# First batches in a written-out order side by side, and the weights' low parts made by accumulating DMAs

**Profiler page.** How to read it: one execution, slowest core, us unless ns; L and a number is a source line. 1 busy time by engine, 2 the same in 40 slices (tenths; PEclk the granted TensorE clock), 3 DMA queues, 4 the chain that set the end, 5 groups by cost and what they waited for, 6 DMA issues and landing times.

```text
span 351.7 us, 6779 instructions
## 1 busy us (share of the span) xinstructions
PE 264.5 (75%) x1615; PEld 220.0 (63%) x1615; DVE 198.7 (57%) x899; ACT 179.1 (51%) x436; POOL 183.4 (52%) x203
## 2 busy tenths in 40 slices
PE   0438373698996999699969969987999999996000
PEld 0125151577785888488749857766888888885000
DVE  3646979784663387347435723652334455459763
ACT  2277444454654366364544544443555655555362
POOL 6082547247467656755763765456433333334673
PEclk9999999999999699989969999999999999999555
DMA  5998001211221121113112211322233100091225
GB/s 132 306 350 242 31 31 47 53 46 41 61 55 45 40 73 43 38 48 84 33 38 55 61 47 38 86 76 71 74 86 79 42 23 22 24 390 44 90 60 149
DMA packets 27971, 29.48 MB, mean 84 GB/s; under 512 B 4538, under 2 KB 21148, under 8 KB 27936
## 3 DMA queue, kind: packets, MB, share of 16 engines
q1 hardware_dynamic: 22672, 20.00, 19.7%
q0 software_dynamic: 4544, 8.93, 7.7%
q10 hardware_dynamic: 720, 0.13, 0.2%
HBM read 17.49 MB, written 12.01 MB: 84 GB/s over the span
## 4 chain that ended last, share of the span: by engine, by line
PE 56%; DVE 14%; ACT 11%; another core or an unknown queue 8%; DMA 4%; issue 3%; POOL 2%; ACTq 1%; DVEq 0%; POOLq 0%
PE bank L1313 13%; PE bank L1264 9%; PE bank L1266 8%; PE bank L1265 8%; PE bank L1297 8%; DMA sb_w_raw<-in_L_ffn_w 3%; ACT sb_row L504 2%; PE bank L1259 2%; PE bank L1217 2%; PE bank L1210 2%; ACT sb_w_raw L595 2%; DVE sb_rs L1119 2%; PE bank L1201 1%; ACT sb_w_raw L577 1%
## 5 line engine op out<-in xcount | busy, mean ns | idle before, releaser
L398 POOL DMA_INDIRECT pair_rows<-sb_y_rows,sb_y_pair x71 | 70.5, 993 | 96.2 <-ACT sb_y_rows L589 80.1
L387 POOL DMA_INDIRECT expert_rows<-sb_row,sb_place x64 | 65.7, 1027 | 36.7 <-DVE sb_place L807 18.6
L1054 DVE TENSOR_TENSOR sb_w_raw<-bank,sb_w_raw 128x512 f32<-128x512 f32 x71 | 49.0, 690 | 46.4 <-PE bank L1266 31.9
L1313 PE MATMUL bank<-sb_w_raw,sb_gatedT 128*128 x568 | 75.0, 275 | 0.0
L1313 PEld LDWEIGHTS bank<-sb_w_raw,sb_gatedT 128*128 128x128 f32 x568 | 69.0, 192 | 0.1
L1264 PE MATMUL bank<-sb_w_parts,sb_x_hi 128*128 x142 | 64.8, 456 | 1.5 <-ACT sb_w_raw L577 0.7
L582 ACT ACTIVATE sb_gatedT<-bank 128x512 f32<-128x512 f32 x71 | 42.5, 599 | 45.0 <-PE bank L1297 26.9
L1047 DVE TENSOR_TENSOR sb_x_lo<-bank,sb_x_hi 128x128 fp32r<-128x128 f32 x71 | 20.5, 289 | 71.5 <-ACT sb_x_hi L572 63.4
L1266 PE MATMUL bank<-sb_w_parts,sb_x_hi 128*128 x142 | 57.8, 407 | 0.0
L1265 PE MATMUL bank<-sb_w_parts,sb_x_lo 128*128 x142 | 57.7, 406 | 0.0
L577 ACT ACTIVATE sb_w_raw<-bank 128x512 f32<-128x512 f32 x71 | 42.7, 601 | 17.4 <-PE bank L1266 16.0
(11 more groups left out here) (155 smaller groups left out, 366.4 us busy)
## 6 DMA issues: line engine op xcount, KB each, us to landing
sb_taken_rows<-expert_rows SPq DMA_DIRECT2D x71, 65.0 KB
sb_w_raw<-in_L_ffn_w SPq DMA_DIRECT2D x2, 2048.0 KB, 13.0
sb_w_raw<-pair_rows SPq DMA_DIRECT2D x2, 1024.0 KB, 6.1
out_dram<-sb_x SPq DMA_DIRECT2D x3, 512.0 KB, 3.2
pair_rows<-sb_y_rows,sb_y_pair POOLq DMA_INDIRECT x71
sb_x<-in_L_attn_x SPq DMA_DIRECT2D x4, 256.0 KB, 7.9
expert_rows<-sb_row,sb_place POOLq DMA_INDIRECT x64
sb_w_raw<-pair_rows SPq DMA_DIRECT2D x2, 512.0 KB, 3.5
```

The lines of the kernel that those rows point to most:

```text
L387: pool.indirect_dma_start(expert_rows[:, :], bass.IndirectOffsetOnAxis(ap=place[b % 2][:, k, j:j + 1], axis=0), row[b % 2][:, j, :], None) ...
L398: pool.indirect_dma_start(pair_rows[:, :], bass.IndirectOffsetOnAxis(ap=y_pair[group % 2][:, t % PAIRS:t % PAIRS + 1], axis=0), y_rows[slo ...
L1054: dve.tensor_tensor(gated[t % 2][:], p_l2[:], silu[t % 2][:], ALU.mult).then_inc(c["gated"], 1)
L1313: last = pe.matmul(p_y[t % 2][:, 0:D], gatedT[t % 2][:, n * P:(n + 1) * P], wo.rearrange("p o d -> p (o d)"), start=(n == 0), stop=(n == F ...
```

**Timings so far.**

| what | before |
|---|---|
| median of 3 runs | 351.8 us (350.19 to 352.12) |
| the profiled execution's own time | 353.44 us |
| its span | 351.7 us |
| busy: PE / DVE / ACT / POOL | 264.5 / 198.7 / 179.1 / 183.4 us |
| mean granted TensorE clock | 0.938 of full speed |

**Computes.**

```python
def step(state, h_t):                 # the recurrent layer, over the 512 tokens
    state = state * decay + h_t
    return (state, state)
inp = mix * xn + (1.0 - mix) * shifted
h = relu(einsum('bsd,ed->bse', inp, W_in) + b_in)
x = x + layernorm(einsum('bsd,ed->bse', scan(step, h), W_out) + b_out)   # xn = layernorm(x)

xn = layernorm(x)                     # the expert layer
weights, selected = top_k(xn @ gate_kernel, 2)      # 8 experts
y = (silu(xn @ w0[e]) * (xn @ w1[e])) @ wo[e]       # w0, w1: 8 x 128 x 512, wo: 8 x 512 x 128
x = x + layernorm(softmax(weights)-weighted sum of the two y)
```

**Change tried.** The rounds before the first tile are no longer walked by slots. Each engine has a written-out list of the steps of batches 0 to 3 (and of batch 4's first normalisation), with two buffers for each intermediate tile, so that two or three batches are under way together. `w_parts` becomes two tiles, `w_hi` and `w_lo`. ScalarE rounds a split of the weights into `w_hi` and then writes its negative into `w_lo`; GpSimd issues one accumulating DMA per matrix that adds the raw weights to `w_lo`. The subtractions on GpSimd and VectorE are gone. GpSimd sends the rows of batches 0 and 1 after both of these DMAs. The table of Sqrt is asked for at the start, and batch 2 is loaded ahead of w0.

```diff
-ROUNDS = range(-4, PHASES - 1)
+ROUNDS = range(PHASES - 1)
-        w_parts = sb("w_parts", [P, 2 * W_CHUNKS, 2, D], F32R)
+        w_hi = sb("w_hi", [P, 2 * W_CHUNKS, D], F32R)
+        w_lo = sb("w_lo", [P, 2 * W_CHUNKS, D], F32R)
-        early = sb("early", [P, 6 * S])
+        early = sb("early", [P, 12 * S])
...
-        def subtract_hi(eng, first, size):
-            span = slice(first, first + size)
-            return eng.tensor_tensor(w_parts[:, span, 1, :], w_raw_chunks[:, span],
-                                     w_parts[:, span, 0, :].bitcast(F32), ALU.subtract)
...
@block.gpsimd
-                if k == -4 and s == 4:
-                    for n in range(W_SPLITS // 2):
-                        pool.wait_ge(s_w_hi, n + 1)
-                        first, size = w_split(n)
-                        subtract_hi(pool, first, size // 2)
-                        subtract_hi(pool, first + size // 2, size // 2).then_inc(s_w0_lo, 1)
...
+            for n, w in enumerate((w0_in, w1_in)):
+                pool.wait_ge(s_minus_hi, (n + 1) * W_SPLITS // 2)
+                pool.dma_start(
+                    w_lo[:, n * W_CHUNKS:(n + 1) * W_CHUNKS].rearrange("p c d -> p (c d)"),
+                    w_raw[:, n * WCOLS:(n + 1) * WCOLS], accum_op=ALU.add,
+                    max_dma_last_dim=2048 * 4).then_inc(s_w_lo[n], 16)
+            for b in (0, 1):
+                for n in range(K * G):
+                    send_row(b, n)
...
@block.scalar
+            act.activation(unused[:], eps[:], ACT.Sqrt)
...
-               act.activation(w_parts[:, first:first + size, 0, :],
-                               w_raw_chunks[:, first:first + size],
+                act.activation(w_hi[:, first:first + size], w_raw_chunks[:, first:first + size],
                                ACT.Copy).then_inc(s_w_hi, 1)
+                act.wait_ge(s_w_hi, n + 1)
+                act.activation(w_lo[:, first:first + size],
+                               w_hi[:, first:first + size].bitcast(F32), ACT.Copy,
+                               scale=-1.0).then_inc(s_minus_hi, 1)
...
+            relu(0)
+            shift(1)
+            round_w(0)
+            round_w(1)
+            root(2, 0, mv2, sd2)
+            root(1, 2, mv1, sd1)
+            relu(1)
+            normalise1(2, 0, G)
+            root(3, 0, mv3, sd3)
+            shift(2)
+            normalise3(0, 0, G)
+            round_w(2)
+            turned(0)
+            root(1, 3, mv1, sd1)
+            root(2, 1, mv2, sd2)
+            round_w(3)
+            normalise1(3, 0, G)
+            root(3, 1, mv3, sd3)
+            relu(2)
+            round_w(4)
+            normalise3(1, 0, G)
+            shift(3)
+            round_w(5)
+            turned(1)
+            round_w(6)
+            round_w(7)
+            root(1, 4, mv1, sd1)
+            root(2, 2, mv2, sd2)
+            relu(3)
+            root(3, 2, mv3, sd3)
+            normalise3(2, 0, G)
+            root(2, 3, mv2, sd2)
+            turned(2)
+            normalise1(4, 0, G)
+            act.activation(unused[:], eps[:], ACT.Silu)
...
@block.vector
+            choose(0)
+            offset3(1)
+            put(0)
+            scan(2)
+            mix_rows(3)
+            top(1)
+            choose(1)
+            start1(4)
+            put(1)
+            start2(2)
+            full_tiles(1)
+            residual(2)
+            start3(2)
+            scan(3)
+            offset3(2)
+            expert_ends(1)
+            experts_past(1)
+            experts_of_tiles(1)
+            start2(3)
+            rows_skipped(1)
+            offset1(4)
+            rows_of_tiles(1)
+            use_tiles(1)
+            top(2)
+            choose(2)
+            put(2)
...
@block.tensor
                 if t == 0:
                     pe.wait_ge(s_w_hi, W_SPLITS)
-                    pe.wait_ge(s_w0_lo, W_SPLITS // 2)
-                    pe.wait_ge(s_w1_lo, 1)
+                    pe.wait_ge(s_w_lo[0], 16)
+                    pe.wait_ge(s_w_lo[1], 16)
```

More of the change, by code:

```diff
@@ L108, in sandwich_kernel @@
         nm2 = sb("nm2", [P, B * G])
-        early = sb("early", [P, 6 * S])
+        early = sb("early", [P, 12 * S])
         mixed, hidden, xn1_flat, shifted, states, xn2T = (
-            early[:, n * S:(n + 1) * S] for n in range(6))
-        xn1 = xn1_flat.rearrange("p (j d) -> p j d", j=G)
+            [early[:, n * S:(n + 1) * S] for n in (k, k + 1)] for k in range(0, 12, 2))
+        xn1 = [flat.rearrange("p (j d) -> p j d", j=G) for flat in xn1_flat]
         row = pair("row", [P, G, ROW])
@@ L201, in sandwich_kernel @@
         s_w_in = [sem("w0_in"), sem("w1_in"), sem("wo_in")]
-        s_w_hi, s_w0_lo, s_w1_lo = sem("w_hi"), sem("w0_lo"), sem("w1_lo")
+        s_w_hi, s_minus_hi = sem("w_hi"), sem("minus_hi")
+        s_w_lo = [sem("w0_lo"), sem("w1_lo")]
         s_pool_const, s_pool_step, s_const = sem("pool_const"), sem("pool_step"), sem("const")
@@ L262, in slots @@
         def slots():
-            for t in range(STEP * ROUNDS[0], TILES + 5):
+            for t in range(TILES + 5):
                 yield t // STEP, t % STEP, t
@@ L292, in _ @@
             load_x(1, 1, 2)
+            load_x(2, 2, 3)
             sp.wait_ge(s_small, 16 * 6)
             load_w(0, w0_in)
-            load_x(2, 2, 3)
             load_x(3, 3, 4)
@@ L477, in normalise1 @@
                 for j in range(first, end):
-                    last = act.activation(xn1[:, j, :], x_tile(b, j), ACT.Identity,
+                    last = act.activation(xn1[b % 2][:, j, :], x_tile(b, j), ACT.Identity,
                                           scale=rs1[b % 2][:, j:j + 1],
@@ L487, in shift @@
                 act.wait_ge(a["xn1T_ps"], b + 1)
-                act.activation(shifted[:, 1:S], p_first(b)[:, 0:S - 1], ACT.Copy,
+                act.activation(shifted[b % 2][:, 1:S], p_first(b)[:, 0:S - 1], ACT.Copy,
                                scale=one_minus_mix[:]).then_inc(a["shifted"], 1)
@@ L492, in relu @@
                 act.wait_ge(a["hidden_ps"], b + 1)
-                act.activation(hidden, p_first(b)[:], ACT.Relu,
+                act.activation(hidden[b % 2], p_first(b)[:], ACT.Relu,
                                bias=b_in[:]).then_inc(a["hidden"], 1)
@@ L510, in turned @@
                 act.wait_ge(a["xn2T_ps"], b + 1)
-                act.activation(xn2T, p_second(b)[:], ACT.Copy).then_inc(a["xn2T"], 1)
+                act.activation(xn2T[b % 2], p_second(b)[:], ACT.Copy).then_inc(a["xn2T"], 1)
             def round_w(n):
@@ L534, in a_slot @@
                         normalise3(b2, 0, 1)
-                    elif s == 4 and is_batch(b2) and b2 >= ROOT3:
+                    elif s == 4 and is_batch(b2):
                         normalise3(b2, 3, 4)
@@ L539, in a_slot @@
                 else:
[L540 to L545, removed]
+                    if s == 3 and is_batch(b2):
+                        normalise3(b2, 1, 3)
                     elif s == 5 and is_batch(b1 + 1):
@@ L549, in a_slot @@
                         normalise1(b1 + 1, 3, 4)
[L550 to L567, removed]
             def first_part(t):
@@ L600, in _ @@
             normalise1(0, 0, G)
+            root(1, 1, mv1, sd1)
+            shift(0)
+            normalise1(1, 0, G)
+            relu(0)
[33 more added lines that the diff above has]
+            act.activation(unused[:], eps[:], ACT.Silu)
             for k, s, t in slots():
@@ L623, in _ @@
             dve.memset(minus_half[:], -0.5)
-            dve.memset(shifted[:, 0:1], 0.0)
+            for n in range(2):
+                dve.memset(shifted[n][:, 0:1], 0.0)
             dve.memset(b_parts[:], 0.0)
@@ L697, in mix_rows @@
                 dve.wait_ge(a["shifted"], b + 1)
-                dve.scalar_tensor_tensor(out=mixed, in0=p_first(b)[:], scalar=mix[:],
-                                         in1=shifted, op0=ALU.mult,
+                dve.scalar_tensor_tensor(out=mixed[b % 2], in0=p_first(b)[:], scalar=mix[:],
+                                         in1=shifted[b % 2], op0=ALU.mult,
                                          op1=ALU.add).then_inc(a["mixed"], 1)
@@ L705, in scan @@
                 dve.wait_ge(a["hidden"], b + 1)
-                dve.tensor_tensor_scan(states, decay_row[:], hidden, 0.0, ALU.mult,
+                dve.tensor_tensor_scan(states[b % 2], decay_row[:], hidden[b % 2], 0.0, ALU.mult,
                                        ALU.add).then_inc(a["states"], 1)
@@ L948, in last_experts @@
                     in1=skipped[:], op0=ALU.add, op1=ALU.add).then_inc(s_table, 1)
[L950 to L957, removed]
             def a_slot(k, s, part):
@@ L993, in a_slot @@
                         experts_past(p)
[L994 to L997, removed]
                 elif s == 2:
@@ L1013, in a_slot @@
                         rows_skipped(p)
[L1014 to L1017, removed]
                 elif s == 4:
@@ L1127, in offset, with start1, start2, start3 @@
```

(71 more changed lines are left out.)

**Outcome.** Slower: a run takes 1.8% more time than it did.

The kernel after took 358.89 us (median of 10 runs, 355.83 to 360.55) against 352.44 us for the kernel before in 10 runs: a ratio of 1.0179, 95% interval 1.014 to 1.0218. It is slower, by some 6 us.

The account below looks back on a forecast made before the run. The send chain before tile 0 bounds: last negation near 48, about 1 us DMA issue, sixteen sends (21 us less 1.31), 3.34 to the tile load at about 72; tile 0 6 us late, so 351.8 + 6, about 358 us, range 350 to 368.

Parts of the forecast that it names:

- The last negation: On ScalarE before tile 0: roundings, negations, normalisations and smaller steps from w0's arrival at 17.52, ending near 48 us.
- the roots, shifts, relus and turned copies: ScalarE's smaller steps before its last negation, estimated at 6 to 7 us together.
- The tile load: Load of tile 0's rows behind the sixteen sends at 1.31 us, issued at about 72 us against 65.38.
- From it to the first expert matmul: Tile load to tile 0's start: 4.4 us before, less about 1 for the finished table load; start near 75.5.
- Nearly all of the delay: Later rounds hang on tile 0, so nearly all of its 6 us delay reaches the end: about 358 us.
- the accumulating DMAs hide behind the sends: On the software queue: the 2 MB accumulating DMAs should hide behind the row sends; if slow, they add to the loss.
- The batches' own steps: Chain before tile 0 closed by ScalarE's table load at 67.30: ends near 64 to 66, some 3 us earlier.

**Why the prediction was right.**

The main cause of the loss is the place of the row sends in GpSimd's order. The kernel after issues no send until ScalarE has negated the last split of the weights and the second accumulating DMA is issued; the sixteen sends then run from 49.52 to 70 us, and tile 0's first expert matmul starts at 76.13 instead of 69.54 us. The number that shows it: with batch 0's eight sends put between the two accumulating DMAs, and nothing else changed, the kernel took 353.01 us, 1.0011 times the kernel before by the ratio (2.0 us more by the medians), against 1.0179. And the old kernel with only batch 0's sends held back took 363.33 us, against 351.0.

How late tile 0 starts is close to how long the kernel takes. Against the kernel before, by the start of the first expert matmul in the trace, by the time of that same traced execution (353.44 us for the kernel before), and by the ratio of times (times 351.0, for the kernel after times 352.44):

| kernel | tile 0 | traced execution | time by the ratio |
|---|---|---|---|
| written-out order, low parts by subtraction | -3.5 us | -5.5 us | -3.5 us |
| kernel after, batch 0's sends between the DMAs | +2.7 us | +2.0 us | +0.4 us |
| kernel after without accumulating DMAs | +5.9 us | +3.7 us | +5.0 us |
| kernel after | +6.6 us | +4.8 us | +6.3 us |
| kernel before, batch 0's sends held back | +11.4 us | +10.7 us | +12.2 us |

Point by point:

- The last negation was forecast near 48 us. It ended at 47.72, and that it came so close is in part luck, as two misses cancelled. The first rounding of w0 began at 18.85 us and not at 17.52 as in the kernel before (batch 2 is now loaded ahead of w0). And the roots, shifts, relus and turned copies, estimated at 6 to 7 us, took about 4.7.
- The tile load was forecast at about 72, after sixteen sends at 1.31 us; they came 1.32 us apart, and it was issued at 72.76. From it to the first expert matmul 3.4 us were allowed, counted in the chain of waits; there 3.59 were measured, and tile 0 started at 76.35 (76.13 in the timeline), for 75.5 forecast.
- Nearly all of the delay was to be carried to the end, for 358 us; the median was 358.89. In the traced pair 4.8 of 6.6 us arrive at the last tile.
- That the accumulating DMAs hide behind the sends held for the time: without them the matmul came only 0.67 us earlier. But they were not free. Batch 0's rows, whose last send began at 59.16, were known to have landed at 65.45, 6.3 us later; without the accumulating DMAs 2.3 us passed (58.60 to 60.90). The Trainium skill, "DMA: Bandwidth & Descriptors", section "SWDGE vs HWDGE vs iDMA", says that an accumulating DMA can only be issued from GpSimd and that one software queue is allocated; so the accumulating DMA and the rows share it. The trace agrees: the software queue's bytes rose from 8.93 to 13.13 MB.
- One step failed. The batches' own steps, which ScalarE's table load closes (begun at 67.30 in the kernel before), were forecast to end a little earlier, near 64 to 66 us. In the kernel after the table load began at 70.55, and batch 2's places, the addresses of its rows, were ready only at 74.42. The forecast missed a wait: batch 2's normalised rows go into the buffer that batch 0's sends read, so late sends hold ScalarE too, here for 10.70 us. With batch 0's sends moved forward, the table load ran from 62.17 to 63.45 and the places were ready at 66.04, so the steps were no longer than forecast and the wait was what was missing. It did not change the time, because the tile load behind batch 1's sends ended later still, if by little: TensorE stood idle for the last 0.97 us before tile 0's rows came.

What the forecast did not separate is that the change is two. The written-out order with the old subtractions took 347.08 us (ratio 0.9900), so the order gains about 3.5 us, and the new way of making the low parts costs about 10 us at tile 0 (66.00 against 76.13). That cost has two parts, and they overlap. The late sends alone are enough for nearly all of it: without the accumulating DMAs, but with all sends behind the last negation, tile 0 starts at 75.46, 9.5 us after the 66.00. With the DMAs and batch 0's sends moved forward it starts at 72.25, still 6.2 us after it: the last send began 1.8 us later (60.77 against 59.00), and from its start to the tile load 8.01 us passed (60.77 to 68.78) against 3.41 (59.00 to 62.41). So moving the sends gives back 3.9 us at tile 0, and what is left then is mostly the rows' wait for the accumulating DMA. The order's gain of 3.5 us pays for more than half of these 6.2, so that kernel comes out near the kernel before.

**What to carry to other kernels.**

A queue that issues in order is a resource with a deadline: before work is put at its head, ask what stands behind it, and what waits for that. Here 16 us of ScalarE's work on the weights, half of it new, and two waits stood ahead of 20 us of sends on which the first tile depended. An engine whose arithmetic was taken away can still be the late one, if what is left on it has to wait for the engine that took the work. Time the parts of a change apart: the order was worth 1%, and the low parts hid it.

**What the runs showed of the hardware that was not expected.**

An accumulating DMA of 2 MB from SBUF to SBUF landed 13.8 us after its issue, about 152 GB/s (the first one of the kernel after; 14.4 us for the second one with batch 0's sends between the two). Rows sent from the same engine behind it landed late: 6.95 us from the start of the last send when it began 10.9 us after the accumulating DMA's issue, 2.23 us when it began 21 us after it, and 2.08 us without such DMAs. Taking out the accumulating DMAs alone shows the same on batch 0's rows: 2.3 us from the start of their last send until they were known to have landed, against 6.3. That the rows queue behind the accumulating DMA's packets fits this, but no run tells it from a sharing of the DMA engines. The Trainium skill, "DMA: Bandwidth & Descriptors", section "Two DMAs through the same engine are not ordered", says that descriptors within one queue of one DMA engine start in order; the 6.95 us agree with that.

TensorE's granted clock, as recorded, fell in the start of the kernel after. These are lines of its stretches (stretch, length, PE busy and count, granted clock, DMA share, GB/s):

```profile
40.00:55.00 15.00, 7.37 (x29) 0.50 0.95 168
...
71.00:73.00 2.00, 0.00 (x0) 0.50 0.02 6
73.00:76.00 3.00, 0.92 (x8) 0.50 0.18 45
76.00:79.00 3.00, 3.00 (x8) 0.50 0.36 88
79.00:82.00 3.00, 3.00 (x20) 0.99 0.29 67
```

It was at 1.00 until about 35 us, after 15 us in which the engine had been busy for 6.3 (20 to 35 us). It then stood at 0.50, the 1.2 GHz level, up to 79 us, and at 0.99, the 2.4 GHz level, once the engine had been busy without a pause from 76 to 79 us. The expert matmuls took 0.43 us each at the lower level and 0.23 at the higher. The kernel before records 1.00 throughout its start, and yet its first six expert matmuls took 0.43 us each as well (in both kernels the very first one a little more). So the lower record in the kernel after is no part of the loss, and a record of 1.00 did not mean the short matmul there.
